# Layer 1 of a two-layer kernel: addressing four tiles before the other four are normalised, and two batches' scores between the two parts

## The chip, the cores and the metric

The kernel runs on one core of a Trainium2 chip. The metric is the device time of one execution in microseconds, as the median of several runs. The core has five engines that run their own instruction streams: TensorE (PE, matrix products; its weight loads are shown as PEld), VectorE (DVE), ScalarE (ACT), GpSimd (POOL) and SyncE (SP, which issues DMAs). They meet through semaphores only.

## The reference

There are two layers on 1024 tokens (4 batches of 256) of width 256. Each layer normalises x, computes an attention-like branch s and a feed-forward branch g, and sets x = x + s * silu(g). Layer 0 has linear attention and a feed-forward part whose weights come out of a table of 16 values. The change lies in layer 1:

```
xn = layernorm(x)
q, k, v = xn @ Wq, xn @ Wk, xn @ Wv
scores = swap(q) @ k / sqrt(8)              # per batch, 256 x 256: features by features
s = swap(softmax(scores) @ swap(v)) @ Wo
p = softmax(xn @ gate_w.T)                  # 64 experts; the best 6 of each token, weights made to sum to 1
buf[e, pos] = xn[token]                     # each expert takes its tokens in order, up to its capacity of 192
y[token] += weight * expert_e(buf[e])       # silu(b @ w_gate) * (b @ w_up) @ w_down
g = y + shared_swiglu(xn)
```

## The kernel before, in words

The 1024 tokens are 8 tiles of 128 rows, in two parts (`hf` 0 and 1) of four tiles (`TH` = 4). In layer 1 each part goes through the same stages. VectorE computes the moments and normalises the rows into `rows` (`normalise`, L1025). TensorE transposes them (L749), ScalarE evicts the transposes into `xT` (`take_xT1`, L653), and TensorE makes the router's logits (L796). VectorE subtracts the peak, ScalarE takes the exponent (`exponents`, L658), VectorE chooses the best six experts (`choose`, L1212) and notes which they are (`locate`, L1229). TensorE counts with triangular and all-one matrices how many earlier tokens chose the same expert (`positions`, L844). VectorE turns that into one row number of `slots` for each token and choice (`address`, L1251); the last step writes `addr_u` and raises `s_addr`. GpSimd then issues 48 indirect DMAs, six for each tile (L550 to L559), which scatter the rows into the DRAM tensor `slots`; before the first it waits for `s_fill`, `s_rows` of its tile and `s_addr` of its part. ScalarE makes the five further copies of each row that these DMAs read, behind the eviction of the tile's qk product (L686). When all 48 have landed (`s_scat`), SyncE reads the slots of the first expert pair back (`load_slots`, L424), TensorE transposes them (L865), and the loop over the 32 pairs of experts begins (`body`, L942, with its gate and up products in L955).

Between these stages TensorE works through a list of jobs, `JOBS` (L313). Before the change it holds, in this order: four qk products and two v products of part 0, the same of part 1, the scores of the four batches, then `vmix`, `mixed` and `shared` for each batch. Positions, transposes and logits are hooked in at fixed places: at the first job of part 1 (`j == EARLY`) come the positions of part 0, then the transposes and the logits of part 1; before the first score come the positions of part 1. Each job has a PSUM bank of its own choice (`bank_of`, L322); a job waits until the job that used its bank before is evicted (`bank_free`, L326). ScalarE evicts most jobs in the order of the list and raises `s_fa` for each. For a score job, VectorE first takes the maxima (L1300), ScalarE then takes the exponents (L693), and VectorE scales by the reciprocal sum (L1304). Before the first `vmix` stands the shared expert's gate and up product (L900 to L908), six groups of matmuls for three row tiles and two parts; it waits for both parts' addresses (L899), as its banks are those of the positions, and from the third group on for VectorE's product of an earlier group (L1311).

VectorE's order is written out by hand (L1270 to L1319). ScalarE's hooks are the square root of part 1 (`root(1)`, before the first v job) and, at the first job of part 1, the eviction of the transposes and the exponents of part 1.

Of the kernel before, what the change touches and what calls it, by code (L numbers as in the profile page):

```python
# [17 lines left out]
P = 128  # L18
# [9 lines left out]
B, S, D = 4, 256, 256  # L28
N = B * S
NT = N // P  # L30
DC = D // P
HALF = 512
NH = N // HALF
# [55 lines left out]
def program(nc, x_d, wqkv_d, wout_d, lut_d, guidx_d, didx_d, wq_d, wk_d, wv_d, wo_d,  # L89
            gate_d, wgu_d, wda_d, wdc_d, shg_d, shu_d, shd_d, out_d, stage=2):  # L90
    ctx = ExitStack()
    with ctx:
# [3 lines left out]
        def sem(name):  # L96
            return ctx.enter_context(nc.semaphore(name))

        ps = ctx.enter_context(nc.psum_tensor("ps", [P, 8, 512], F32))
# [3 lines left out]
        xT = sb("xT", [P, DC, N])  # L103
# [209 lines left out]
        JOBS = ([(kind, i) for hf in range(NH) for kind, i in [("qk", hf * TH + t) for t in range(TH)]  # L313
                 + [("v", c * NH + hf) for c in range(DC)]] + [("score", b) for b in range(B)]
                + [("vmix", b) for b in range(B)] + [("mixed", b) for b in range(B)] + [("shared", b) for b in range(B)])
        BY_DVE = ("vmix",)
        EARLY = TH + DC
        POSITIONS_BEFORE = {("qk", TH): 0, ("score", 0): 1}

        ROOT_BEFORE = ("v", 0)  # L320

        def bank_of(j):  # L322

            return j % 2 if j < EARLY else j % 4

        def bank_free(eng, j):  # L326

            earlier = [i for i in range(j) if bank_of(i) == bank_of(j)]
            if earlier:
                by_dve = JOBS[earlier[-1]][0] in BY_DVE  # L330
                n = sum((kind in BY_DVE) == by_dve for kind, _ in JOBS[:earlier[-1] + 1])
                eng.wait_ge(s_fd if by_dve else s_fa, n)
# [275 lines left out]
        def _(act):  # L608
# [44 lines left out]
            def take_xT1(hf):  # L653
                act.wait_ge(s_tr, NT + TH * (hf + 1))
                act.copy(xT[:, 1, half[hf]], ps[:, 2 * hf + 1]).then_inc(s_xTb, 1)
                act.copy(xT[:, 0, half[hf]], ps[:, 2 * hf]).then_inc(s_xTa, 1)
# [19 lines left out]

            for j, (kind, n) in enumerate(JOBS):
                if (kind, n) == ROOT_BEFORE:
                    root(1)
                if j == EARLY:  # L680
                    take_xT1(1)
                    exponents(1)
# [65 lines left out]
        def _(pe):  # L748
            def transposes(xn, ready, tiles):  # L749
                for t in tiles:  # L750
                    pe.wait_ge(ready, t + 1)
                    for c in range(DC):
                        mm = pe.transpose(ps[:, 2 * (t // TH) + c, (t % TH) * P:(t % TH + 1) * P],
                                          xn(t)[:, c * P:(c + 1) * P], ident[:])
                    mm.then_inc(s_tr, 1)
# [116 lines left out]
            for j, (kind, n) in enumerate(JOBS):  # L872
# [3 lines left out]
                if j == EARLY:  # L876
                    transposes(lambda t: rows[:, t, 0], s_xn1, range(TH, NT))
                    logits(1)
# [9 lines left out]
                elif kind == "score":  # L888
                    if n == 0:
                        pe.wait_ge(s_fa, NT + DC * NH)  # L890
# [41 lines left out]
            pe.wait_ge(s_fa, sum(kind not in BY_DVE for kind, _ in JOBS[:-2]))  # L932
# [5 lines left out]
            pe.wait_ge(s_fa, sum(kind not in BY_DVE for kind, _ in JOBS))  # L938
# [71 lines left out]
        def _(dve):  # L1010
# [267 lines left out]
            fill_rows(0)  # L1278
            normalise(3, tiles_of[1], row_of, s_xn1)
            address(0)  # L1280
# [15 lines left out]
            first_score = JOBS.index(("score", 0))  # L1296
            for n in range(B):
                j = first_score + n
                dve.wait_ge(s_job, j + 1)
                link(dve.tensor_reduce(amax[:, n], ps[:, bank_of(j)].rearrange("p (c f) -> p c f", c=DC), AX.X, ALU.max))  # L1300
                dve.tensor_scalar(amax[:, n], amax[:, n], -HEAD1 ** -0.5, None, ALU.mult).then_inc(s_nmax, 1)
            for n in range(B):
                dve.wait_ge(s_fa, first_score + n + 1)
# [134 lines left out]
```

## Time and profile before

| | |
|---|---|
| median of 3 runs | 451.42 us (450.69 to 453.79) |
| profiled execution | 453.45 us, of which its span (first to last instruction) is 451.2 us |
| TensorE | busy 408.4 us, 91% of the span |
| VectorE | busy 253.1 us, 56% |
| ScalarE | busy 151.4 us, 34% |
| GpSimd | busy 176.8 us, 39% |
| chain that ended last | PE 50%, DVE 21%, POOL 10%, issue 7%, DMA 6%, ACT 3% |

The busy shares are averages over stages with different limits. The chain is followed back from the last instruction to what released each step. In the chain, "issue" is time in which the engine waited for nothing that the profile shows. In a timeline, the bracket at the end of a row holds the idle time of the engine before it and what ended it, as far as the profile can infer it; where the engine named there had long been done, it was another.

### The profile page before, as it was taken

What the parts mean: (1) busy time and instruction counts of PE and PEld (TensorE: products, weight loads), DVE (VectorE), ACT (ScalarE), POOL (GpSimd) and SP (SyncE); (2) the same over time, 40 slices, a digit from 0 to 9 for tenths busy, and PEclk for the clock granted to TensorE, in tenths of its full rate; (3) what the DMA queues carried; (4) which work ended last, traced back from release to release, by engine and by line L of the source; (5) the groups of instructions that cost most, each with busy time, mean ns of one, the idle gap of its engine ahead of it and who ended that gap; (6) DMA issues with size and microseconds to landing.
All of it is one profiled execution on the core that took longest, in us unless ns stands there. A gap on an engine that the chain in (4) does not pass through costs nothing.

```text
span 451.2 us, 9021 instructions
## 1 busy us (share of the span) xinstructions
PE 408.4 (91%) x2012; PEld 285.2 (63%) x2015; DVE 253.1 (56%) x674; ACT 151.4 (34%) x322; POOL 176.8 (39%) x184
## 2 busy tenths in 40 slices
PE   0999999899789899799769999999999999999694
PEld 0544444348575455358667887878877877787473
DVE  4998999999988689231013333344233423343356
ACT  1695031121144663212213433433443334343001
POOL 8980000028312067777603435352535333535100
PEclk9999999999888999899969999999999999999999
DMA  7999999682020012222245998999689967943994
GB/s 258 344 330 309 342 410 409 200 253 92 1 65 0 1 59 104 96 99 87 71 126 173 281 300 242 281 331 298 221 264 316 296 188 255 291 129 117 409 410 146
DMA packets 49663, 97.07 MB, mean 215 GB/s; under 512 B 6765, under 2 KB 24933, under 8 KB 49633
## 3 DMA queue, kind: packets, MB, share of 16 engines
q1 hardware_dynamic: 43632, 85.17, 58.2%
q0 software_dynamic: 5856, 11.54, 7.3%
q8 instruction: 13, 0.21, 0.2%
q14 instruction: 18, 0.14, 0.1%
q10 hardware_dynamic: 144, 0.01, 0.0%
HBM read 60.95 MB, written 39.93 MB: 224 GB/s over the span
## 4 chain that ended last, share of the span: by engine, by line
PE 50%; DVE 21%; POOL 10%; issue 7%; DMA 6%; ACT 3%; SPq 1%; POOLq 1%; DVEq 0%
PE ps L955 21%; POOL slots L556 9%; PE ps L979 6%; PE ps L768 5%; PE ps L983 4%; PE ps L865 4%; DMA R<-parts 4%; PE ps L780 3%; DVE A L1171 3%; DVE ring L1094 2%; PE ps L988 2%; DVE ring L1089 2%; PE ps L823 1%; DVE H L1048 1%; DVE W L1094 1%
## 5 line engine op out<-in xcount | busy, mean ns | idle before, releaser
L571 POOL DMA_INDIRECT parts<-H,target x73 | 70.2, 962 | 117.2 <-issue 63.6
L955 PE MATMUL ps<-A,ring 128*112 128x128 f32 (+3 forms) x768 | 103.9, 293 | 1.4 <-issue 1.3
L955 PEld LDWEIGHTS ps<-A,ring 128*112 128x112 f32 (+1 forms) x768 | 96.3, 184 | 13.0 <-issue 12.9
L1365 DVE TENSOR_TENSOR H<-ps,L 64x128 f32<-64x128 f32 (+1 forms) x64 | 19.8, 309 | 108.1 <-ACT L L722 105.1
L556 POOL DMA_INDIRECT slots<-R,addr_u x48 | 48.8, 1017 | 32.4 <-ACT R L686 18.1
L733 ACT ACTIVATE H<-ps,weight 128x256 f32<-128x256 f32 (+1 forms) x79 | 33.4, 469 | 57.8 <-PE ps L983 39.6
L722 ACT ACTIVATE L<-ps 112x256 f32<-112x256 f32 (+1 forms) x64 | 26.2, 409 | 48.3 <-PE ps L955 46.8
L792 PE MATMUL ps<-xT,W 128*128 128x512 f32 (+1 forms) x88 | 39.0, 597 | 2.8 <-DVE H L1048 1.6
L540 POOL TENSOR_TENSOR A<-A 128x512 f32<-128x512 f32 x4 | 10.8, 2698 | 66.9 <-DVE A L1138 66.9
L979 PE MATMUL ps<-ring,L 112*128 112x256 f32 x128 | 34.9, 394 | 1.0 <-issue 0.7
L792 PEld LDWEIGHTS ps<-xT,W 128*128 128x128 f32 (+1 forms) x88 | 16.1, 187 | 25.3 <-issue 23.8
L865 PE MATMUL ps<-ident,A 128*128 128x128 f32 x158 | 23.2, 279 | 5.9 <-DMA A<-slots 5.9
L1327 DVE COPY A<-ps 128x256 f32<-128x256 f32 (+1 forms) x32 | 14.9, 467 | 18.4 <-PE ps L865 17.4
L906 PE MATMUL ps<-xT,W 128*128 128x512 f32 (+1 forms) x48 | 22.7, 633 | 2.4 <-DVE H L1311 2.4
L979 PEld LDWEIGHTS ps<-ring,L 112*128 112x128 f32 x128 | 20.5, 189 | 6.7 <-DVE L L1368 3.2
L534 POOL TENSOR_SCALAR R<-ident_b,lut_p 128x128 bf16<-128x128 bf16 x18 | 23.8, 1342 | 0.2 <-POOL lut_p L527 0.2
L865 PEld LDWEIGHTS ps<-ident,A 128*128 128x128 f32 x158 | 19.0, 144 | 6.5 <-issue 6.3
L983 PE MATMUL ps<-ring,H 64*128 64x256 f32 x128 | 22.5, 428 | 0.0
L768 PE MATMUL ps<-xT,H 128*128 128x512 f32 x48 | 21.9, 618 | 0.0
L813 PE MATMUL ps<-W,H 128*128 128x256 f32 (+1 forms) x96 | 21.1, 379 | 0.6 <-DVE H L1048 0.6
L780 PE MATMUL ps<-R 128*128 128x512 bf16 x94 | 20.6, 379 | 0.1
L813 PEld LDWEIGHTS ps<-W,H 128*128 128x128 f32 (+1 forms) x96 | 18.1, 190 | 3.9 <-issue 1.4
(172 smaller groups left out, 598.6 us busy)
## 6 DMA issues: line engine op xcount, KB each, us to landing
ring<-in_wgu SPq DMA_DIRECT2D x32, 704.0 KB, 4.7
slots<-zeros SPq DMA_DIRECT2D x1, 12384.0 KB, 48.8
A<-slots SPq DMA_DIRECT2D x64, 129.0 KB, 3.1
ring<-in_wda SPq DMA_DIRECT2D x32, 224.0 KB, 4.8
parts<-zeros SPq DMA_DIRECT2D x1, 6144.0 KB, 62.4
R<-parts SPq DMA_DIRECT2D x8, 768.0 KB, 12.6
late<-zeros SPq DMA_DIRECT2D x1, 4096.0 KB, 36.9
ring<-in_wdc SPq DMA_DIRECT2D x32, 128.0 KB, 5.0
```

The source lines that it names most:

```text
L556: pool.indirect_dma_start(out=slots, out_offset=bass.IndirectOffsetOnAxis(ap=addr_u[:, n:n + 1], axis=0), in_=rows[:, t, k], in_offset=Non ...
L571: pool.indirect_dma_start(out=out, in_=ye[0:m, u, e, j], out_offset=bass.IndirectOffsetOnAxis(ap=target[0:m, u, e, j:j + 1], axis=0), in_o ...
L722: act.activation(sg[0:FA, b, e, :, 0:n], gates[:, :, 0:n], ACT.Silu).then_inc(s_se, 1)
L733: ins = act.activation(ye[0:m, u, e, j], ps[0:m, 6 + e, j * D:(j + 1) * D], ACT.Copy, scale=weight[0:m, u, e, j:j + 1])
L768: mm = pe.matmul(ps[:, 4 + i % 4], wqkv[:, c, m * P:(m + 1) * P], xT[:, c, half[hf]], start=c == 0, stop=c == DC - 1)
L780: mm = pe.matmul(ps[:, n], diag[:, k, i], dmask[:, k % DMASKS, n * 512:(n + 1) * 512], start=k == 0 and i == 0, stop=k == LUT - 1 and i == ...
L792: mm = pe.matmul(ps[0:last - first, 2 * (j % 2) + bank], wgu0[:, c, lo + first:lo + last], xT[:, c, half[hf]], start=c == 0, stop=c == DC - 1)
L813: mm = pe.matmul(ps[:, 4 + t // 2, t % 2 * D:(t % 2 + 1) * D], h0[0:m, f, t * P:(t + 1) * P], wd0[0:m, f], start=f == 0, stop=f == FT - 1)
L865: mm = pe.transpose(ps[:, e, lo:lo + P], xe[:, u, e, j, c * P:(c + 1) * P], ident[:])
L955: mm = pe.matmul(out, rgu[u][:, e, c, lo:lo + m], xeT[:, b, e, c, 0:n], start=c == 0, stop=c == DC - 1)
L979: pe.matmul(to, ha[0:FA, b, e, slot], rda[u][0:FA, e], start=True, stop=False)
L983: mm = pe.matmul(to, hc[own, b, e, slot], rdc[u][own], start=False, stop=True)
```

## The change

VectorE runs `address(0)` before, not after, it normalises the rows of part 1. The positions of part 0, which `address(0)` reads, move on TensorE from behind all six jobs of part 0 to behind its first two. The scores of batches 0 and 1 move from the end to between the jobs of part 0 and those of part 1, in banks 2 and 3; they wait for the eviction of part 0's last v job. The transposes of part 1 therefore go through banks 0 and 1 instead of 2 and 3, and the jobs of part 1 alternate between banks 0 and 1 instead of going round four. ScalarE's order is kept by a list of its own (`TAKEN`), in which all scores still stand behind all qk and v jobs; `taken` gives the count of `s_fa` or `s_fd` at which a job is evicted.

```diff
--- before.py
+++ after.py
@@ -310,26 +310,31 @@
         half = [slice(hf * HALF, (hf + 1) * HALF) for hf in range(NH)]
         TH = NT // NH
 
-        JOBS = ([(kind, i) for hf in range(NH) for kind, i in [("qk", hf * TH + t) for t in range(TH)]
-                 + [("v", c * NH + hf) for c in range(DC)]] + [("score", b) for b in range(B)]
-                + [("vmix", b) for b in range(B)] + [("mixed", b) for b in range(B)] + [("shared", b) for b in range(B)])
+        qkv1 = [[("qk", hf * TH + t) for t in range(TH)] + [("v", c * NH + hf) for c in range(DC)] for hf in range(NH)]
+        scores_of = [[("score", hf * (B // NH) + b) for b in range(B // NH)] for hf in range(NH)]
+        mixes = [("vmix", b) for b in range(B)] + [("mixed", b) for b in range(B)] + [("shared", b) for b in range(B)]
+        JOBS = qkv1[0] + scores_of[0] + qkv1[1] + scores_of[1] + mixes
         BY_DVE = ("vmix",)
-        EARLY = TH + DC
-        POSITIONS_BEFORE = {("qk", TH): 0, ("score", 0): 1}
-
-        ROOT_BEFORE = ("v", 0)
+        TAKEN = [job for job in qkv1[0] + qkv1[1] + scores_of[0] + scores_of[1] + mixes if job[0] not in BY_DVE]
+        MIXED = [job for job in JOBS if job[0] in BY_DVE]
+        EARLY = JOBS.index(("vmix", 0))
+        POSITIONS_BEFORE = {("qk", 2): 0, ("score", B // NH): 1}
 
         def bank_of(j):
 
+            if JOBS[j] in scores_of[0]:
+                return 2 + j % 2
             return j % 2 if j < EARLY else j % 4
+
+        def taken(job):
+            return (MIXED if job[0] in BY_DVE else TAKEN).index(job) + 1
 
         def bank_free(eng, j):
 
             earlier = [i for i in range(j) if bank_of(i) == bank_of(j)]
             if earlier:
-                by_dve = JOBS[earlier[-1]][0] in BY_DVE
-                n = sum((kind in BY_DVE) == by_dve for kind, _ in JOBS[:earlier[-1] + 1])
-                eng.wait_ge(s_fd if by_dve else s_fa, n)
+                job = JOBS[earlier[-1]]
+                eng.wait_ge(s_fd if job[0] in BY_DVE else s_fa, taken(job))
 
         GU1 = [(f, hf) for f in range(FST) for hf in range(NH)]
         slots = nc.dram_tensor("slots", (E * CAP, ROW), F32, kind="Internal").ap()
@@ -652,8 +657,8 @@
 
             def take_xT1(hf):
                 act.wait_ge(s_tr, NT + TH * (hf + 1))
-                act.copy(xT[:, 1, half[hf]], ps[:, 2 * hf + 1]).then_inc(s_xTb, 1)
-                act.copy(xT[:, 0, half[hf]], ps[:, 2 * hf]).then_inc(s_xTa, 1)
+                act.copy(xT[:, 1, half[hf]], ps[:, 1]).then_inc(s_xTb, 1)
+                act.copy(xT[:, 0, half[hf]], ps[:, 0]).then_inc(s_xTa, 1)
 
             def exponents(hf):
                 act.wait_ge(s_sub, hf + 1)
@@ -674,10 +679,11 @@
 
                 by_size(act, full, take)
 
-            for j, (kind, n) in enumerate(JOBS):
-                if (kind, n) == ROOT_BEFORE:
+            for kind, n in TAKEN:
+                j = JOBS.index((kind, n))
+                if (kind, n) == ("v", 0):
                     root(1)
-                if j == EARLY:
+                if (kind, n) == ("qk", TH):
                     take_xT1(1)
                     exponents(1)
                 if kind == "qk":
@@ -746,11 +752,11 @@
 
         @block.tensor
         def _(pe):
-            def transposes(xn, ready, tiles):
+            def transposes(xn, ready, tiles, banks=(0, 2)):
                 for t in tiles:
                     pe.wait_ge(ready, t + 1)
                     for c in range(DC):
-                        mm = pe.transpose(ps[:, 2 * (t // TH) + c, (t % TH) * P:(t % TH + 1) * P],
+                        mm = pe.transpose(ps[:, banks[t // TH] + c, (t % TH) * P:(t % TH + 1) * P],
                                           xn(t)[:, c * P:(c + 1) * P], ident[:])
                     mm.then_inc(s_tr, 1)
 
@@ -873,8 +879,9 @@
                 bank = ps[:, bank_of(j)]
                 if (kind, n) in POSITIONS_BEFORE:
                     positions(POSITIONS_BEFORE[kind, n])
-                if j == EARLY:
-                    transposes(lambda t: rows[:, t, 0], s_xn1, range(TH, NT))
+                if (kind, n) == ("qk", TH):
+                    pe.wait_ge(s_fa, taken(qkv1[0][-1]))
+                    transposes(lambda t: rows[:, t, 0], s_xn1, range(TH, NT), banks=(0, 0))
                     logits(1)
                 if (kind, n) != ("vmix", 0):
                     bank_free(pe, j)
@@ -887,7 +894,9 @@
                         mm = pe.matmul(bank, wv[:, c, m * P:(m + 1) * P], xT[:, c, half[hf]], start=c == 0, stop=c == DC - 1)
                 elif kind == "score":
                     if n == 0:
-                        pe.wait_ge(s_fa, NT + DC * NH)
+                        pe.wait_ge(s_sg0, NT // 2)
+                    if n % (B // NH) == 0:
+                        pe.wait_ge(s_fa, taken(qkv1[n * NH // B][-1]))
                     for m in range(DC):
                         for c in range(DC):
                             t = n * DC + c
@@ -929,13 +938,13 @@
                                            start=f == 0, stop=f == FST - 1)
                 mm.then_inc(s_job, 1)
 
-            pe.wait_ge(s_fa, sum(kind not in BY_DVE for kind, _ in JOBS[:-2]))
+            pe.wait_ge(s_fa, len(TAKEN) - 2)
             pe.wait_ge(s_sizes, 1)
             pe.wait_ge(s_xz, 1)
             full = full_of(pe, 0)
             for e in range(2):
                 transpose_slots(0, e, 1, full[e])
-            pe.wait_ge(s_fa, sum(kind not in BY_DVE for kind, _ in JOBS))
+            pe.wait_ge(s_fa, len(TAKEN))
 
             pe.wait_ge(s_hz, 1)
 
@@ -1276,8 +1285,8 @@
             locate(0)
             moments(x1_ready, tiles_of[1])
             fill_rows(0)
+            address(0)
             normalise(3, tiles_of[1], row_of, s_xn1)
-            address(0)
             subtract_peak(1)
             choose(1)
             locate(1)
@@ -1293,14 +1302,13 @@
 
             dve.memset(xe[REST:, :, :, 1], 0.0).then_inc(s_xz, 1)
 
-            first_score = JOBS.index(("score", 0))
             for n in range(B):
-                j = first_score + n
+                j = JOBS.index(("score", n))
                 dve.wait_ge(s_job, j + 1)
                 link(dve.tensor_reduce(amax[:, n], ps[:, bank_of(j)].rearrange("p (c f) -> p c f", c=DC), AX.X, ALU.max))
                 dve.tensor_scalar(amax[:, n], amax[:, n], -HEAD1 ** -0.5, None, ALU.mult).then_inc(s_nmax, 1)
             for n in range(B):
-                dve.wait_ge(s_fa, first_score + n + 1)
+                dve.wait_ge(s_fa, taken(("score", n)))
                 link(dve.reciprocal(asum[:, n], asum[:, n]))
                 for c in range(DC):
                     ins = dve.tensor_scalar(attn[:, n, c], attn[:, n, c], asum[:, n, c:c + 1], None, ALU.mult)
```

## Rows read from the trace of the kernel before

**Rows 1.** Chain of waits, 222 to 237 us: start us, us, what

```profile
222.20 2.40 DMA slots<-R,addr_u
...
230.79 5.40 PE ps L955 x24
```

**Rows 2.** Timeline of GpSimd, the scatter: start us, us, instructions, idle before and releaser

```profile
160.01 1.21 POOL L556 DMA_INDIRECT slots<-R,addr_u  x1 [18.09 <-ACT R L686]
...
222.20 0.97 POOL L556 DMA_INDIRECT slots<-R,addr_u  x1 [0.30 <-issue]
```

**Rows 3.** Timeline of TensorE, 128 to 240 us

```profile
128.08 1.03 PE L753 MATMUL ps<-ident,R 128*128 128x128 f32 x8
130.33 1.97 PE L804 MATMUL ps<-gatew,xT 128*128 128x64 f32 x16 [1.21 <-ACT xT L656]
...
139.62 7.03 PE L883 MATMUL ps<-W,xT 128*128 128x512 f32 x16
...
150.66 1.41 PE L753 MATMUL ps<-ident,R 128*128 128x128 f32 x8 [0.30 <-DVE R L1031]
153.28 1.97 PE L804 MATMUL ps<-gatew,xT 128*128 128x64 f32 x16 [1.21 <-ACT xT L656]
...
165.44 0.27 PE L849 MATMUL ps<-A,before 128*128 128x256 bf16 x1
...
166.37 7.15 PE L894 MATMUL ps<-H 128*128 128x256 f32 x32
173.35 7.03 PE L906 MATMUL ps<-xT,W 128*128 128x512 f32 x16
182.81 15.70 PE L906 MATMUL ps<-xT,W 128*128 128x512 f32 x32 [2.43 <-DVE H L1311]
...
212.16 10.55 PE L928 MATMUL ps<-W,H 128*128 128x256 f32 x48
228.56 1.54 PE L865 MATMUL ps<-ident,A 128*128 128x128 f32 x6 [5.86 <-DMA A<-slots]
...
236.02 0.82 PE L865 MATMUL ps<-ident,A 128*128 128x128 f32 x6
...
239.28 3.52 PE L955 MATMUL ps<-A,ring 128*112 128x128 f32 x24
```

**Rows 4.** Timeline of VectorE, 146 to 183 us

```profile
146.44 0.18 DVE L1249 COPY R<-token 128x24 f32<-128x24 f32 x1
...
150.19 1.38 DVE L1031 TENSOR_SCALAR R<-x_sb,mv,rstd 128x256 f32<-128x256 f32 x4
151.49 0.41 DVE L1259 TENSOR_SCALAR A<-ps 128x256 f32<-128x256 f32 x1
...
156.64 0.18 DVE L1267 CAST addr_u<-addr 128x24 uint32<-128x24 f32 x1
...
160.97 0.33 DVE L1227 TENSOR_SCALAR A<-A 128x256 bf16<-128x256 f32 x1
...
166.35 0.23 DVE L1257 TENSOR_TENSOR count<-ps,A 128x64 f32<-128x64 f32 x1 [1.12 <-PE ps L852]
...
182.06 1.29 DVE L1311 TENSOR_TENSOR H<-ps,L 128x512 f32<-128x512 f32 x2 [0.17 <-ACT L L702]
```

**Rows 5.** Timeline of ScalarE, evictions of the first part's v jobs

```profile
149.85 1.06 ACT L668 COPY H<-ps 128x512 f32<-128x512 f32 x2
```

**Rows 6.** Windows of 4 us: each engine's busy us, TensorE's granted clock (PEclk), DMA

```profile
132.00:136.00 4.00, 3.17 (x10) 2.48 (x10) 3.31 (x11) 0.42 (x1) 0.00 (x0) 0.53 0.00 2
136.00:140.00 4.00, 4.00 (x12) 3.08 (x11) 2.28 (x14) 0.00 (x0) 1.27 (x1) 0.61 0.00 0
...
152.00:156.00 4.00, 2.79 (x20) 2.27 (x19) 3.90 (x7) 2.36 (x3) 0.00 (x0) 1.00 0.02 4
...
184.00:188.00 4.00, 4.00 (x7) 1.70 (x6) 0.00 (x0) 0.00 (x0) 3.09 (x4) 0.64 0.29 106
...
232.00:236.00 4.00, 4.00 (x20) 3.97 (x20) 0.58 (x2) 0.81 (x2) 0.00 (x0) 0.67 0.47 122
```

## The prediction, made before the changed kernel was run

> **What bounds the kernel now.** I read the chain of waits first, then the timelines of GpSimd, TensorE, VectorE and ScalarE over the stretch that the change touches, then the granted clock. The chain shows that from about 157 to 222 us nothing but GpSimd's queue counts: 48 indirect DMAs scatter the token rows into `slots`; the last one lands 2.40 us after its start [rows 1], the slot tiles are read back, and only then does TensorE transpose them. The first of the 48 starts at 160.01, the last at 222.20 [rows 2]: 62.19 us for 47 steps, 1.32 us a step, and GpSimd has nothing else to do. So a start that is x earlier is an end that is x earlier, as long as the later rows and addresses are ready in time.
>
> TensorE is the second thing to see. It ends the shared expert at 212.16 + 10.55 = 222.71 and idles 5.86 us until the slots are in [rows 3]. That is all the slack it has. The idle costs twice: the granted clock is 0.67 on average over 232 to 236 [rows 6], so it ran at 1.2 GHz for the first part, and the 24 matmuls of the first expert pair take 5.40 us [rows 1] where the second pair's take 3.52 [rows 3]. From there on TensorE is busy to the end of the experts, so what is won at 236 us is won at the end.
>
> **What releases GpSimd, and what changes there.** GpSimd waits for the addresses of the first four tiles. VectorE finishes `fill_rows(0)` with the instruction at 146.44, then waits for ScalarE's root, normalises the other part, and starts `address(0)` at 151.49; `addr_u` is done at 156.64 + 0.18 = 156.82 [rows 4]. The change puts `address(0)` ahead of `normalise`. Its input is `positions(0)` from TensorE, which the change also moves, from behind six jobs to behind two: TensorE starts the jobs at 139.62, four qk jobs take 7.03 (1.76 each) [rows 3], so two are done at 143.1, and the position matmuls (the four of tile part 0, half of the eight that take 166.37 − 165.44 = 0.93 [rows 3]) at 143.7. VectorE comes at 146.6. So `address(0)` starts **4.9 us earlier** and GpSimd with it. The row copy that it also needs for tile 0 is made by ScalarE behind the first qk job and is not moved. The 3.2 us between 156.82 and 160.01 [rows 2, 4] I keep: the same instructions stand in the same order on that queue. The step of 1.32 us I keep too: it is the mean over a stretch in which VectorE did the same work beside it. SP queues its slot reads behind the scatter; they move with it. Slots in: 228.56 − 4.9 = **223.7**.
>
> **What it costs on TensorE.** Two batches' scores, which stood behind everything, now stand between the parts. Step by step:
> - two qk jobs, positions, two qk, two v jobs: 139.62 + 7.03 + 0.5 + 3.6 (two v jobs at the pace of a qk job) = 150.8.
> - the scores now wait for the eviction of the second v job. ScalarE evicted both in 1.06 us from 149.85 [rows 5], behind a table load and the root; with the third and fourth qk 0.5 us later this becomes about 150.4 to 151.5. TensorE stands 0.7 us; queued behind it are the scores, the transposes and the whole second part.
> - 16 score matmuls: half of 7.15 [rows 3] = 3.6, to 155.1.
> - `normalise` now follows `address(0)` on VectorE and is done at about 146.6 + 5.3 + 1.6 = 153.5 (5.3 for the addressing, 156.82 − 151.49; 1.6 with 1.38 for the four rows [rows 4]), so it does not hold up the transposes: 8 of them, 1.03, to 156.1; then 1.21 of waiting for their eviction, as before [rows 3]. The logits start at 157.3 instead of 153.28: **4.05 us late**.
> - from the logits to the positions of the second part, 153.28 to 165.44 [rows 3], the order stands. The qk jobs have two banks instead of four there. A job takes 1.76 on TensorE; in the first part, which always had two banks, four of them ran in 7.03 without a stall, so I take nothing (ends: 0, and about 1 us if ScalarE's exponent comes in late). VectorE made the mask 161.30 − 156.82 = 4.5 us after it turned to the second part [rows 4]; after the change it can start at the end of the logits, 159.3, and is ready at 164, ahead of the positions at 169.5.
> - VectorE's second addressing therefore starts at 166.35 + 4.05 = 170.4. All that follows on it (sizes, the score maxima, the normalised weights, the first product of the shared expert at 182.06 [rows 4]) moves by the same 4.05. That GpSimd needs these addresses only for its 25th DMA, at about 187, hides them there; if that cover went, each us would be a us of the scatter.
> - the shared expert's first 16 matmuls need the second addresses: 175.9 instead of 173.35. The waiting costs nothing, as the other 32 wait for the first product, now 186.1, and start at 186.9 instead of 182.81.
>
> So TensorE ends the shared expert at 222.71 + 4.05 = **226.8**, 3.1 us behind the slots: TensorE, not GpSimd, becomes what the first pair waits for.
>
> One size is not in the trace: how long the low clock lasts when TensorE stands 3.8 us (183.1 to 186.9) instead of 2.43. After the 2.43 the granted clock is 0.64 over 184 to 188 [rows 6], and the 32 matmuls took 15.70, against 14.06 at the pace of the first 16: 1.64 lost, already in the sum. Ends: nothing more, and once more as much, 1.7; I take nothing more, as the wait is of the same kind. By the Trainium skill, "TensorE: Matmul & The Clock Gate", section "HAM oscillation — how this bites in real kernels", a wait that lets the clock fall makes the next burst start cold each time; by that rule the 1.64 is paid here as before, and the trace agrees with its 15.70.
>
> **The sum**, against the profiled execution (span 451.2, time 453.45):
> - transposes of the first slots at 226.8 instead of 228.56: −1.8.
> - from there to the first expert matmul: 230.79 − 228.56 = 2.23 [rows 1, 3]. Six transposes at full clock take 0.82 instead of 1.54 [rows 3], but ScalarE now has the last eviction of the shared expert (0.6) just ahead of the slot copy. Ends 1.5 and 2.2; I take 1.8: −0.4.
> - TensorE has not stood idle for long, so the 24 matmuls take 3.52 instead of 5.40: −1.9 (the second pair has the same form, so there is no more to win; the other end is 0, if the clock falls all the same).
>
> Together **−4.1**: 449.35 for the profiled execution. The median of the runs, 451.42, lies 2.03 below that execution's time; from the median I forecast **447.3 us**, 0.9% faster.
>
> **Rivals.**
> - **The clock takes it back (slower).** TensorE gets sparser between the parts: a wait for ScalarE, transposes, another wait, 16 small logit matmuls. Just such a stretch at 128 to 132 was followed by granted clocks of 0.53 and 0.61 over 132 to 140 [rows 6], some 6.9 us at 1.2 GHz, which is 3.4 lost on work that would fill it. Before, this fell beside VectorE's work; now the second part stands on the path. With the 1.7 more in the shared expert the lag is 4.05 + 3.4 + 1.7 = 9.2, the transposes start at 231.9, the pair ends at 237.2 instead of 236.19: 452.4. It decides from a lag of 8.2 us on. Against it: the same stretch of the second part, before, had the full clock over 152 to 156 [rows 6]. The clock-gate page named above, section "What's actually happening", has the throttled state as the default and activity as what releases it; by that rule this case is possible in any execution. Chance 0.18, with 0.05 of it at more than 1% slower.
> - **TensorE is less late than I think**, and the scatter still decides: slots at 223.7, −4.9 − 0.4 − 1.9 = −7.2, 444.2. It needs a lag under 1 us. For it: VectorE, not TensorE, held several of these steps before. Against it: 3.6 us of scores stand ahead of the second part's transposes in any case. Chance 0.12, with part-way cases.
> - **The scatter does not start earlier**: the change moves the addressing, but GpSimd stands as long in front of its first DMA, or VectorE's work holds its descriptors up for more than the 3.1 us of slack. Then the slots come at up to 228.56 as before, TensorE stands 1.8 instead of 5.86, and only the clock is won: −2.3, 449.1. For it: the row of the first DMA names ScalarE's row copy, not the addresses, as what ended the wait [rows 2]. Against it: the copy of tile 0 is made behind the first qk job, 16 us before, and the queue holds nothing else in front. Chance 0.08.
>
> **How the numbers follow.** The forecast has 0.62, and reaches from −2.5 to −5.5. The range for 8 in 10 reaches from the second rival's end, 444.2, to 451.2, where the first rival's smaller forms lie. About 1% is what a measurement here tells from no change; that is below 446.9. A third of the forecast (0.22) and the second rival (0.12) lie there: faster 0.34; slower 0.05; within 1% 0.61.
>
> **What would show it.** `address(0)` starts near 146.6 and the first scatter DMA near 155; the last near 217. The logits of the second part start near 157.3, `count` is read near 170.4, the other 32 shared matmuls start near 186.9. The first slot transposes follow the shared expert without a gap near 226.8, and the 24 matmuls behind them take about 3.5 at a granted clock of 1. A gap ahead of these transposes would say that the scatter still decides; a later count, or a low clock in 157 to 170, the first rival. If the lag on TensorE is over 8 us, the prediction is wrong in sign.

## The result and the profile after

The changed kernel takes 447.09 us (median of 20 executions, 444.08 to 452.72) against 451.98 for the kernel before in the same call: ratio 0.9912, 95% interval 0.9887 to 0.9938. The ratio is taken over fast executions alone, without the changed kernel's three slowest; the two medians by themselves give 0.989. The forecast was 447.3. The profiled execution has a span of 445.2 us, 6.0 less than before. Not all of that is the change. The executions of each kernel fall into two groups, some 3 us apart before and some 4 after, and the trace of before comes from the upper one, that of after from the lower. TensorE's timeline shows where (start us, us, instructions, idle before and releaser):

```profile
132.58 3.72 PE L829 MATMUL ps<-wout,A 128*128 128x256 f32 x16 [0.83 <-DVE A L1181]
136.14 3.60 PE L890 MATMUL ps<-W,xT 128*128 128x512 f32 x8
...
147.94 3.69 PE L903 MATMUL ps<-H 128*128 128x256 f32 x16 [0.97 <-ACT H L673]
...
153.71 1.97 PE L810 MATMUL ps<-gatew,xT 128*128 128x64 f32 x16 [1.21 <-ACT xT L661]
155.52 7.08 PE L890 MATMUL ps<-W,xT 128*128 128x512 f32 x16
...
172.41 7.11 PE L915 MATMUL ps<-xT,W 128*128 128x512 f32 x16 [1.91 <-DVE addr_u L1276]
183.19 16.88 PE L915 MATMUL ps<-xT,W 128*128 128x512 f32 x32 [3.67 <-DVE H L1319]
...
224.10 0.82 PE L871 MATMUL ps<-ident,A 128*128 128x128 f32 x6
226.43 3.52 PE L964 MATMUL ps<-A,ring 128*112 128x128 f32 x24 [1.52 <-ACT A L678]
```

The out-projection of part 1, which the change does not touch, takes 3.72 us at 132.58; it took 6.65 before, in a stretch where the granted clock was 0.53 and 0.61 [rows 6]. Here it is 1.00 (windows of 4 us; busy us and instructions of PE, PEld, DVE, ACT and POOL, then granted clock and DMA):

```profile
132.00:136.00 4.00, 3.42 (x16) 3.03 (x17) 3.28 (x13) 0.42 (x1) 0.00 (x0) 1.00 0.01 2
...
184.00:188.00 4.00, 4.00 (x6) 1.69 (x5) 0.00 (x0) 0.00 (x0) 3.09 (x4) 0.50 0.29 106
188.00:192.00 4.00, 4.00 (x9) 1.67 (x8) 0.69 (x1) 0.60 (x1) 3.09 (x4) 0.87 0.30 108
...
228.00:232.00 4.00, 4.00 (x27) 3.29 (x25) 2.26 (x11) 0.86 (x2) 0.00 (x0) 1.00 0.38 96
```

The second and third row lie in the shared expert's 32 matmuls (0.50 and 0.87), the last in the first pair's 24 (1.00). Since the out-projection shifts all that follows, I count every step from TensorE's first qk job, 139.62 before [rows 3] and 136.14 after. The 6.0 us divide into 3.48 ahead of that job (2.93 of it the out-projection), 2.76 from there to the end of the first expert pair's 24 matmuls (230.79 + 5.40 − 139.62 = 96.57 before, 226.43 + 3.52 − 136.14 = 93.81 after), and −0.24 behind it. **The change itself is the 2.76.**

VectorE's timeline:

```profile
144.83 0.18 DVE L1258 COPY R<-token 128x24 f32<-128x24 f32 x1
144.91 0.42 DVE L1268 TENSOR_SCALAR A<-ps 128x256 f32<-128x256 f32 x1
...
150.06 0.18 DVE L1276 CAST addr_u<-addr 128x24 uint32<-128x24 f32 x1
...
166.79 0.23 DVE L1266 TENSOR_TENSOR count<-ps,A 128x64 f32<-128x64 f32 x1 [2.72 <-PE ps L858]
```

`address(0)` starts 0.08 us behind the start of the last instruction of `fill_rows(0)` (144.83); before, 5.05 lay between (146.44 and 151.49 [rows 4]). GpSimd's timeline, the first, the slowest and the last of the 48 scatter DMAs:

```profile
153.72 1.21 POOL L561 DMA_INDIRECT slots<-R,addr_u  x1 [13.40 <-issue]
...
161.63 2.35 POOL L561 DMA_INDIRECT slots<-R,addr_u  x1 [0.30 <-issue]
...
215.79 0.97 POOL L561 DMA_INDIRECT slots<-R,addr_u  x1 [0.30 <-issue]
```

The scatter takes 215.79 − 153.72 = 62.07 us from first start to last start, as before (62.19 [rows 2]); it is early as a whole. Counted from the first qk job it starts at 153.72 − 136.14 = 17.58 instead of 160.01 − 139.62 = 20.39, so 2.81 us earlier.

### The profile page after: what moved, and what is told of

The parts are those of the page before. It is cut to its first block, busy times and chain, and to the rows that moved or that the text cites. A ratio compares the mean times of both kernels' runs of the same rounds, so it can differ in the third digit from the quotient of the medians.

```text
span 445.2 us, 9025 instructions
## 1 busy us (share of the span) xinstructions
PE 404.5 (91%) x2014; PEld 282.2 (63%) x2015; DVE 253.7 (57%) x674; ACT 151.8 (34%) x322; POOL 176.7 (40%) x184
## 4 chain that ended last, share of the span: by engine, by line
PE 61%; DVE 22%; DMA 5%; ACT 4%; issue 4%; POOLq 1%; SPq 1%; POOL 1%; ACTq 0%; DVEq 0%
PE ps L964 20%; PE ps L988 6%; PE ps L774 5%; PE ps L992 4%; DMA R<-parts 4%; PE ps L915 4%; PE ps L786 3%; PE ps L871 3%; DVE A L1180 3%; PE ps L890 3%; PE ps L937 2%; DVE ring L1103 2%; PE ps L997 2%; DVE ring L1098 2%; PE ps L929 2%
## 5 line engine op out<-in xcount | busy, mean ns | idle before, releaser
L964 PE MATMUL ps<-A,ring 128*112 128x128 f32 (+3 forms) x768 | 102.0, 289 | 2.5 <-ACT A L678 1.5
L964 PEld LDWEIGHTS ps<-A,ring 128*112 128x112 f32 (+1 forms) x768 | 94.4, 182 | 14.0 <-issue 12.2
L798 PE MATMUL ps<-xT,W 128*128 128x512 f32 (+1 forms) x88 | 39.0, 596 | 2.9 <-DVE H L1057 1.7
L798 PEld LDWEIGHTS ps<-xT,W 128*128 128x128 f32 (+1 forms) x88 | 16.1, 187 | 25.4 <-issue 23.8
L915 PE MATMUL ps<-xT,W 128*128 128x512 f32 (+1 forms) x48 | 24.0, 661 | 5.6 <-DVE H L1319 3.7
L915 PEld LDWEIGHTS ps<-xT,W 128*128 128x128 f32 (+1 forms) x48 | 9.6, 205 | 19.5 <-issue 15.0
```

Source lines behind the costliest of these rows:

```text
L798: mm = pe.matmul(ps[0:last - first, 2 * (j % 2) + bank], wgu0[:, c, lo + first:lo + last], xT[:, c, half[hf]], start=c == 0, stop=c == DC - 1)
L915: mm3 = pe.matmul(ps[0:m, 4 + 2 * (i % 2) + g], w[:, c, f * P:f * P + m], xT[:, c, half[hf]], start=c == 0, stop=c == DC - 1)
L964: mm = pe.matmul(out, rgu[u][:, e, c, lo:lo + m], xeT[:, b, e, c, 0:n], start=c == 0, stop=c == DC - 1)
```

## The experiments

Each kernel was timed with the kernel before on the same chip. Line numbers in the traces of changed kernels are shifted by their edits; `L759` or `L757` are the transposes, `L865` to `L873` the transposes of the slots, `L906` to `L919` the shared expert's gate and up products, `L964` and its neighbours those of the experts. An idle matmul is one into a PSUM bank that nobody reads.

**One half of the change at a time.** Scores at the end again, with four banks for part 1 as before, the rest as changed:

```diff
-JOBS = qkv1[0] + scores_of[0] + qkv1[1] + scores_of[1] + mixes
+JOBS = qkv1[0] + qkv1[1] + scores_of[0] + scores_of[1] + mixes
...
```

> The changed kernel with one part undone: all four batches' scores stand behind both parts again, and part 1 goes round four banks; the early addressing stays. Theory (the scores fill a hole on TensorE that normalising behind the addressing opens anyway): TensorE runs out of work about 11 us after its first qk job and stands some 4 us until the rows of part 1 are normalised; the logits of part 1 start at most 1 us earlier after that job than in the changed kernel (17.6 us), and the time is that of the changed kernel within 1.5 us, 446 to 448.5. Rival (the scores between are a plain cost of 3.6 us on the path): logits 3.6 us earlier, slots read back at the scatter's limit, 2 us faster than the changed kernel, about 445.

Measured: 448.69 us, ratio 0.9943 (0.9914 to 0.9972). TensorE's timeline:

```profile
136.38 3.60 PE L887 MATMUL ps<-W,xT 128*128 128x512 f32 x8
...
151.07 1.76 PE L757 MATMUL ps<-ident,R 128*128 128x128 f32 x8 [3.87 <-DVE R L1037]
154.04 3.64 PE L808 MATMUL ps<-gatew,xT 128*128 128x64 f32 x16 [1.21 <-ACT xT L659]
157.47 9.34 PE L887 MATMUL ps<-W,xT 128*128 128x512 f32 x16
```

It stands 3.87 us for the normalised rows, as expected. The logits start 154.04 − 136.38 = 17.66 us after the first qk job, where the changed kernel has 17.57: not earlier at all. The clock falls in the wait (0.50 granted over 154 to 162), and the logits and the four qk jobs behind them take 3.64 and 9.34 instead of 1.97 and 7.08. The scores between the parts fill a wait that the early addressing opens; the rival is out.

And the other half undone, addressing behind normalising:

```diff
-            address(0)
             normalise(3, tiles_of[1], row_of, s_xn1)
+            address(0)
             subtract_peak(1)
```

> The changed kernel with the other part undone: VectorE normalises part 1 first and addresses after it; the scores stay between. Theory (TensorE sets the start of the first pair, with 2 us of slack on the scatter's side): the first scatter DMA starts 3.6 us later than in the changed kernel, measured from the first qk job; the slots come in 1.6 us behind TensorE's last shared matmul instead of ahead of it; the time is 1.6 us more, 448.7, and still 2 to 3 less than before, as the clock stays up. Rival (the scatter alone sets it): 3.6 more, 450.7, or all of the gain gone, 452.

Measured: 448.59 us, ratio 0.9966 (0.9929 to 1.0003). GpSimd's first scatter DMA, and TensorE:

```profile
157.00 1.21 POOL L561 DMA_INDIRECT slots<-R,addr_u  x1 [16.71 <-issue]
...
218.24 0.97 POOL L561 DMA_INDIRECT slots<-R,addr_u  x1 [0.30 <-issue]
```

```profile
136.10 3.60 PE L890 MATMUL ps<-W,xT 128*128 128x512 f32 x8
...
224.51 0.92 PE L871 MATMUL ps<-ident,A 128*128 128x128 f32 x6 [0.34 <-DMA A<-slots]
226.72 3.52 PE L964 MATMUL ps<-A,ring 128*112 128x128 f32 x24 [1.29 <-issue]
```

The scatter starts 3.3 us later than in the changed kernel (157.00 − 136.10 = 20.90 after the first qk job). TensorE waits for the slots for only 0.34 us, not the 1.6 that I expected, and the 24 matmuls begin 226.72 − 136.10 = 90.62 after the first qk job instead of 90.29. So 3.3 us on the scatter show as 0.33: the scatter itself ran in 61.24 instead of 62.07, and the transposes start 224.51 − 218.24 = 6.27 behind its last DMA, by which I estimate that the slots of the changed kernel (215.79) were there at 222.06, 2.04 ahead of TensorE. The median, 448.59, lies near the 448.7 that I expected, but by chance: it has both groups in it, and the wait that was to make it did not come. The four kernels at the end of this section are a better comparison.

**The clock in the first pair.** The kernel before, with idle matmuls in TensorE's wait for the slots:

```diff
             pe.wait_ge(s_fa, sum(kind not in BY_DVE for kind, _ in JOBS[:-2]))
+            for _ in range(5):
+                pe.matmul(ps[:, 7], ident[:], xT[:, 0, 0:HALF], start=True, stop=True)
```

> The kernel before with five idle 128x512 matmuls into a free bank, behind the shared expert, where TensorE otherwise stands 5.86 us. Nothing else is moved. Theory (the low clock after that wait costs 2.6 us in the first pair): the 24 matmuls of the first pair take 3.5 instead of 5.4, the transposes 0.8 instead of 1.5, 2.6 us faster than before, ratio 0.994. Rival (the first pair is long for other reasons, slots or weights not in): no change.

Measured: 449.18 us, ratio 0.9968 (0.9931 to 1.0005).

```profile
225.19 0.96 PE L865 MATMUL ps<-ident,A 128*128 128x128 f32 x6
227.55 3.52 PE L957 MATMUL ps<-A,ring 128*112 128x128 f32 x24 [1.40 <-issue]
```

The 24 matmuls take 3.52 instead of 5.40. The other 0.7 that I expected did not come: from the start of the transposes to the first expert matmul it is 2.36 us, with the transposes at full clock (1.00 granted over 224 to 228), and was 2.23. What sets that stretch is not the speed of the transposes. In the median the gain is 1.4 us, not separable from zero by its interval; the trace carries this one.

**The clock in the shared expert.** The changed kernel, with four idle matmuls in the 3.67 us wait:

```diff
+                            if i == 2:
+                                pe.wait_ge(s_fa, taken(("score", 0)))
+                                for _ in range(4):
+                                    pe.matmul(ps[:, 2], ident[:], xT[:, 0, half[0]], start=True, stop=True)
                             if i >= 2:
                                 pe.wait_ge(s_h1, i - 1)
```

> The changed kernel with four idle 128x512 matmuls into a bank that the scores have left, in the 3.67 us in which TensorE waits for the shared expert's first product. Theory (the other 32 shared matmuls take 16.88 instead of 14.06 because the clock falls in that wait, and they lie on the path): they take 14.1 to 14.5, TensorE is ready 2.4 to 2.8 us earlier, the first slot transposes start 1.9 us earlier, where the scatter's limit stands; about 445. Rival (the path is set elsewhere, by the scatter or the first product alone): no change, 447.

Measured: 446.64 us, ratio 0.9893 (0.9852 to 0.9933).

```profile
176.15 8.80 PE L919 MATMUL ps<-xT,W 128*128 128x512 f32 x16 [2.04 <-DVE addr_u L1280]
...
188.22 13.90 PE L919 MATMUL ps<-xT,W 128*128 128x512 f32 x32
```

The 32 matmuls take 13.90 instead of 16.88, at a granted clock of 1.00 over 184 to 192. In this execution the clock had already fallen in the 2.0 us wait ahead of the first 16 (0.60 over 176 to 180, and 8.80 us instead of 7.11), so the idle matmuls end late and the 32 start 188.22 − 139.76 = 48.46 after the first qk job instead of 47.05. Net the first transposes come 226.16 − 139.76 = 86.40 after it, 1.56 earlier. The median is only 0.45 below the changed kernel's, which the intervals do not separate, as half of its 12 executions lie in the upper group; the lower six lie at 444.0 to 444.6 against some 446.8 in the changed kernel. By the trace and by this group the low clock in the shared expert is on the path.

**VectorE's way to the first product.** The changed kernel, with the memset of the slot tiles moved from ahead of the score maxima to behind the vmix copies:

```diff
-            dve.memset(xe[REST:, :, :, 1], 0.0).then_inc(s_xz, 1)
-
             for n in range(B):
                 j = JOBS.index(("score", n))
...
+            dve.memset(xe[REST:, :, :, 1], 0.0).then_inc(s_xz, 1)
+
             def take_slots(u, uses, n, added, full, region=None):
```

> The changed kernel with VectorE's 1.78 us memset of the slot tiles moved from ahead of the score maxima to behind the shared expert's products and vmix copies. Theory (VectorE's way from the second addressing to the first product is what TensorE's last stretch hangs on): first product and second group of shared matmuls 1.8 us earlier, its wait 1.9 instead of 3.67 us, its 32 matmuls 14.1 to 16.9; TensorE is ready for the first slots 1.8 us earlier or more; the scatter allows 2.0; time 1.8 to 2.0 less than the changed kernel. Rival (the scatter sets it): no change against the changed kernel.

Measured: 447.51 us, ratio 0.9914 (0.9884 to 0.9944): no gain.

```profile
180.75 14.00 PE L915 MATMUL ps<-xT,W 128*128 128x512 f32 x32 [1.44 <-DVE H L1317]
...
222.05 1.04 PE L871 MATMUL ps<-ident,A 128*128 128x128 f32 x6 [3.10 <-DMA A<-slots]
224.25 6.14 PE L964 MATMUL ps<-A,ring 128*112 128x128 f32 x24 [1.16 <-issue]
```

The theory held up to the last row. The wait shrinks to 1.44, the 32 matmuls run at 14.00, and TensorE is done some 5 us earlier. Then it stands 3.10 us for the slots, which come at 222.05; that is the scatter's limit. The clock falls (0.60 and 0.54 granted over 222 to 230), and the 24 matmuls take **6.14**. What was won ahead of the slots is given back behind them: counted from the first qk job (135.95) the transposes start at 86.10 instead of 87.96, and the 24 matmuls end at 94.44 instead of 93.81. By the Trainium skill, "TensorE: Matmul & The Clock Gate", section "HAM oscillation — how this bites in real kernels", a wait for data that lets the clock fall makes the burst behind it start cold; this trace agrees, with 6.14 against 3.52.

With the maxima of batches 0 and 1 also taken early (`maxima` holds the loop that took all four):

```diff
             normalise(3, tiles_of[1], row_of, s_xn1)
+            maxima(range(B // NH))
             subtract_peak(1)
...
-            for n in range(B):
...
+            maxima(range(B // NH, B))
```

> As the kernel with the memset late, and the maxima of batches 0 and 1 are taken in the 4 us in which VectorE waits for the logits of part 1, so that ScalarE can take their exponents early. Theory: the first product comes 3.8 us earlier than in the changed kernel, the shared expert's matmuls run on without a wait, TensorE is ready at 4 to 6 us before the changed kernel and now waits 2 to 4 us for the scatter; the clock falls in that wait, the first pair takes up to 5.4 instead of 3.5, and the time is 0 to 2 us less than the changed kernel, no better than with the memset alone. Rival (the clock does not matter there): 2 us less, with the first pair at 3.5.

Measured: 446.76 us, ratio 0.9895 (0.9859 to 0.9931), within a microsecond of the last one. The profiled execution is one with the slow out-projection (6.57 us): TensorE comes late and waits only 0.43 us for the slots, so it does not test the clock. The next kernel does:

```diff
             pe.wait_ge(s_fa, len(TAKEN) - 2)
+            for _ in range(4):
+                pe.matmul(ps[:, 7], ident[:], xT[:, 0, half[0]], start=True, stop=True)
```

> As the kernel with the early maxima, and four idle 128x512 matmuls into a free bank behind the shared expert, where TensorE waits for the slots. Theory: the first pair takes 3.5 at full clock, 2 us less than the changed kernel and up to 1.9 less than with the early maxima alone. Rival (the clock does not matter there): as with the early maxima alone.

Measured: 444.93 us, ratio 0.9875 (0.9835 to 0.9915), 1.8 below the last one. Four of the six executions lie at 444.7 to 445.0, below all six of the last one, two at 447.1 and 447.4.

```profile
172.44 20.84 PE L915 MATMUL ps<-xT,W 128*128 128x512 f32 x48 [1.91 <-DVE addr_u L1278]
...
221.97 0.91 PE L871 MATMUL ps<-ident,A 128*128 128x128 f32 x6 [1.05 <-DMA A<-slots]
224.17 3.52 PE L966 MATMUL ps<-A,ring 128*112 128x128 f32 x24 [1.29 <-issue]
```

All 48 shared matmuls run on in 20.84 us without a wait, the slots come at 221.97, and the 24 matmuls take 3.52.

**The two groups.** The same kernel, with two idle matmuls beside the logits of part 0:

```diff
                 transposes(lambda t: rows[:, t, 0], s_xn1, range(TH))
+                pe.matmul(ps[:, 5], ident[:], h0[:, 0, half[0]], start=True, stop=True)
                 logits(0)
+                pe.matmul(ps[:, 5], ident[:], h0[:, 0, half[0]], start=True, stop=True)
             outs(1)
```

> As the kernel with the slots' idle matmuls, and one idle 128x512 matmul ahead of and one behind the logits of part 0, where TensorE waits 1.21 and 0.83 us. Theory (the executions of one kernel fall into two groups some 3.7 us apart because the out-projection of part 1, 16 matmuls, takes 6.65 us at the low clock in one and 3.72 in the other, and the waits ahead of it let the clock fall): 3.7 us always, all executions in the lower group, spread under 2 us, median 2 us below the kernel without them. Rival (the two groups come from elsewhere): both groups stay, no change.

Measured: **444.74 us**, 444.39 to 445.35, ratio 0.9854 (0.9818 to 0.9889): one group, and the fastest of all, below both kernels. The median itself is only 0.2 under the kernel without them, as that one happened to run mostly in the lower group; the 2 us that I expected were wrong.

```profile
133.28 3.72 PE L829 MATMUL ps<-wout,A 128*128 128x256 f32 x16
...
223.09 0.82 PE L873 MATMUL ps<-ident,A 128*128 128x128 f32 x6
223.94 3.52 PE L968 MATMUL ps<-A,ring 128*112 128x128 f32 x24
```

Finally the same two matmuls in the kernel before, the changed kernel and its two halves, which takes the slow out-projection out of the comparison:

> The kernel before with the two idle matmuls around the logits of part 0, which bring the executions into one group. Theory: the out-projection of part 1 takes 3.72 always, all executions near the lower group of before, 448.5 to 450.5. Rival (the two groups come from elsewhere in this kernel): both groups stay.

> The changed kernel with the same two idle matmuls. Compared with the kernel before so treated, this gives the change alone. Theory (the changed trace read from its first qk job: first slot transposes 1.0 earlier, the way from there to the first expert matmul as long as before, the first 24 matmuls 1.9 shorter): 2.8 less, 446 to 447.5. Rival (the sum of the prediction): 4.1 less. Rival (the median of the unselected runs): 4.9 less.

> The kernel with the scores between and the addressing late, with the same two idle matmuls. Theory (the scatter's 3.3 us only just show, the slots come 0.3 us behind TensorE): 0.3 to 0.5 more than the changed kernel so treated. Rival (the prediction's slots, 1.6 behind): 1.6 more.

> The kernel with the addressing early and all scores at the end, with the same two idle matmuls. Theory (TensorE stands 3.9 us for the rows of part 1, the clock falls after it and the second part is late by about as much as the scores would have cost): 0.5 to 1.7 more than the changed kernel so treated. Rival (scores between are a cost): less than the changed kernel.

| with the two idle matmuls | median us | ratio to before (95%) |
|---|---|---|
| kernel before | 449.87 (448.95 to 450.68) | 0.9967 (0.9939 to 0.9995) |
| scores between, addressing late | 447.60 (446.78 to 451.18) | 0.9936 (0.9903 to 0.9968) |
| addressing early, scores at the end | 447.82 (447.39 to 449.58) | 0.9938 (0.9910 to 0.9966) |
| changed kernel | 446.48 (444.19 to 446.60) | 0.9889 (0.9844 to 0.9934) |

TensorE in the kernel before and in the changed one:

```profile
136.53 7.03 PE L885 MATMUL ps<-W,xT 128*128 128x512 f32 x16
...
225.33 1.54 PE L867 MATMUL ps<-ident,A 128*128 128x128 f32 x6 [5.72 <-DMA A<-slots]
227.53 5.53 PE L957 MATMUL ps<-A,ring 128*112 128x128 f32 x24 [0.66 <-issue]
```

```profile
135.97 3.60 PE L892 MATMUL ps<-W,xT 128*128 128x512 f32 x8
...
223.82 0.82 PE L873 MATMUL ps<-ident,A 128*128 128x128 f32 x6
226.14 3.52 PE L966 MATMUL ps<-A,ring 128*112 128x128 f32 x24 [1.51 <-ACT A L678]
```

and in the two halves, first the late addressing, then the scores at the end (their first qk jobs start at 136.46 and 135.88):

```profile
225.40 0.92 PE L873 MATMUL ps<-ident,A 128*128 128x128 f32 x6 [0.29 <-DMA A<-slots]
227.60 3.52 PE L966 MATMUL ps<-A,ring 128*112 128x128 f32 x24 [1.28 <-issue]
```

```profile
224.82 0.82 PE L871 MATMUL ps<-ident,A 128*128 128x128 f32 x6
227.22 3.52 PE L963 MATMUL ps<-A,ring 128*112 128x128 f32 x24 [1.57 <-ACT A L676]
```

The kernel before is in one group now; of the changed kernel five executions lie within 0.2 us and one 2.2 below them, and the late addressing still spreads over 4.4. The change is worth 449.87 − 446.48 = **3.4 us** by the medians, and by the traces, from the first qk job to the end of the 24 matmuls, 96.53 − 93.69 = **2.8 us**. The 4.1 of the sum and the 4.9 of the raw medians are both too much, though with 6 and 12 executions the 3.4 does not exclude a value somewhat nearer to either.

Each half alone gives 2.1 to 2.3, and the second half then adds 1.1 to 1.3; every execution of either half lies above all six of the changed kernel, and 20 of the 24 below all 12 of before. The two do not add up, and the traces show why. The slots' transposes start 88.94 us after the first qk job in both halves (88.41 and 89.25 without the two matmuls), 88.80 in the kernel before and 87.85 in the changed one. So neither half brings them earlier by more than 0.4. Each mainly closes TensorE's 5.7 us wait, and with the wait goes the low clock behind it: 3.52 instead of 5.53 for the 24 matmuls. The scores between do it by making TensorE later. The early addressing brings the last scatter DMA 2.9 us earlier (215.54 − 135.88 = 79.66 against 219.09 − 136.53 = 82.56), but TensorE, which stands 3.88 us for the rows of part 1 and then runs its four qk jobs in 9.10, ends the shared expert some 6 us later as well. Both together bring the transposes forward by about 1 us.

For the late addressing I had expected 0.3 to 0.5, and the medians say 1.1. In its profiled execution the slots are 0.29 us late, and the rest lies in part 1, whose four qk jobs took 8.55 there, at a granted clock of 0.63 over 156 to 160. That does not hang on the late addressing: the same kernel without the two matmuls has 7.08, and the same jobs took 8.58 in the kernel before with idle matmuls in its wait for the slots, 8.78 with the maxima early and 8.69 in the fastest kernel, with granted clocks of 0.57 to 0.63. What decides in which execution it happens stays open.

## Why the prediction was right or wrong

- **The start of the addresses**: right in its reason; the size, 4.9, holds for one of the two groups only. 4.97 us of waiting and normalising went from between `fill_rows(0)` and `address(0)`, GpSimd's first DMA follows `addr_u` by 3.5 us (3.2 kept), and the scatter's length is unchanged. But the 5.05 was read in an execution with the slow out-projection, where VectorE starts the last instruction of `fill_rows(0)` 6.82 us after the first qk job. In the kernel before with idle matmuls in its wait for the slots, where the out-projection was fast, it starts it 8.69 after that job (136.31), and only 3.18 us lie between:

```profile
145.00 0.18 DVE L1251 COPY R<-token 128x24 f32<-128x24 f32 x1
...
148.18 0.41 DVE L1261 TENSOR_SCALAR A<-ps 128x256 f32<-128x256 f32 x1
```

In the trace of after it is 8.69 too. So counted from that job the scatter is 2.81 us early and not 4.9, and undoing the early addressing delayed it by 3.3. With the slow out-projection the 4.9 holds: the changed kernel with idle matmuls in the shared expert has its first DMA at 155.20 − 139.76 = 15.44, 4.95 earlier than before:

```profile
155.20 1.21 POOL L561 DMA_INDIRECT slots<-R,addr_u  x1 [13.13 <-issue]
```

The forecast did not need the difference, as the slots were still some 2 us ahead of TensorE (3.1 forecast).
- **The lag on TensorE**: right. The logits are 17.57 − 13.66 = 3.91 late after the first qk job (4.05 forecast), the second `count` 3.92, the 32 shared matmuls 3.86. The wait for the v evictions is 0.97 (0.7 forecast). The qk jobs on two banks take 7.08, as on four. The first 16 shared matmuls wait 1.91 for the second addresses, at no cost.
- **The clock in the shared expert**: mis-sized. I added nothing for the longer wait; the 32 matmuls took 16.88 instead of 15.70, 1.18 more, inside the stated bound of 1.7; the granted clock is 0.50 over 184 to 188 where it was 0.64. The kernel with idle matmuls there showed that it lies on the path. Hence the transposes came 0.98 earlier instead of 1.8.
- **From the transposes to the first expert matmul**: wrong. I took −0.4 and it is +0.1. The chain of waits of the changed kernel shows what stands there (start us, us, what):

```profile
224.30 0.51 ACT A L673
...
224.83 0.16 ACTq L371
...
225.26 0.38 ACT A L678
225.64 0.79 issue
```

ScalarE evicts the shared expert's last bank, then runs through its own branch instructions, copies the slots at 225.26, and TensorE's issue takes 0.79 more. The faster transposes lie beside this. But ScalarE's eviction is not what sets the length either: with the memset late it is long done when the slots come, and the stretch is 2.20 all the same, 1.16 of it idle behind the transposes with nothing in the profile that TensorE waits for. The kernel before with idle matmuls has 2.36, with 1.40 of that kind. So the step that failed is that faster transposes shorten this stretch; what holds it at 2.2 to 2.4 stays open.
- **The first pair at full clock**: right, 3.52 for 5.40, and the kernel before showed it by itself.
- **The sum**: −1.0 + 0.1 − 1.9 = −2.8 where I had −4.1. That the median nevertheless fell within 0.2 us of the forecast is chance: 13 of the changed kernel's 20 executions lie under 448, in the lower group, and 8 of the 20 of before under 451, in theirs. The sign and the main reasons held; the low clock in the shared expert was sized too small, and the stretch behind the transposes did not shorten at all.
- **The rivals**: the clock did take something back in the shared expert, 1.18 of the 5.1 us that the first rival put together; it decided from 4.1 on. Between the parts the granted clock was 1.00 over 148 to 164 in the trace of after, but four other profiled executions, one of them of the kernel before, had it at 0.57 to 0.63 over 4 us there and lost 1.5 to 1.7 us on the four qk jobs. So this part of the rival happens in some executions, at about half the price that it named. TensorE was not less late, and the scatter did start earlier. The scatter's limit lies 86.10 us after the first qk job (memset late), 1.9 ahead of what TensorE made of it.

## What to carry to other kernels

Where two chains end at the same point, shortening one wins only as far as the other's slack, and each half of such a change may win most of it alone. Behind a wait of TensorE, count the burst at the low clock as part of the wait: here it was 1.9 to 2.6 us on top of waits of 3 to 6 us, and a few idle matmuls won it back. Align two traces at an instruction that the change does not touch, and not at the span's start, before a difference is put down to the change. Even then a wait read from one execution need not hold for the next: the one that this change removes was 5.05 us in one and 3.18 in another.

## What was not expected of the hardware

The out-projection of part 1 runs at 3.72 or 6.65 us in programs that are the same up to there, behind waits of 1.21 and 0.83 us. With two idle matmuls beside these waits it took 3.64 to 3.72 in all five profiled executions, and the 12 executions of the kernel before lay within 1.8 us, where 29 without them in the same call spread over 5.5. In the fastest kernel the first expert matmul starts 223.94 − 223.09 = 0.85 us after the first slot transpose, not the 2.2 to 2.4 of the others: its idle matmuls were still running when the slots came. By the other traces the slots were in at about 221.4 (6.3 us behind the last scatter DMA at 215.13), so the first expert matmul comes some 2.5 behind them here too. That TensorE's instructions were issued meanwhile fits, but it was not tested alone.

One scatter DMA takes 2.35 us instead of 0.97, at 161.63, beside this instruction of VectorE with two inputs in SBUF:

```profile
161.37 1.76 DVE L1245 TENSOR_TENSOR A<-ie,top_f 128x1536 bf16<-128x1536 f32 x1
```

By the Trainium skill, "GPSIMD Engine Reference", section "8. Key points", GpSimd shares its SBUF interfaces with VectorE and contends with instructions that have two SBUF inputs. The trace agrees in this place. So do all 14 profiled executions, in which this instruction starts anywhere between 159.24 and 165.39: in each of them the one scatter DMA that runs beside its end is the longest of the 48, 1.40 to 2.49 us. No run here took the instruction away.
